# The one-hot blocks of the token table: four operations with broadcast operands for eighteen narrow ones

**Profile.** One profiled execution on the slowest core, in us unless ns is written; L12 is line 12 of the kernel. 1 busy time (PEld: TensorE's weight loads), 2 busy tenths in 40 slices (PEclk: granted clock), 3 DMA queues, 4 the chain that ended last, 5 costly groups with the idle time before them and its releaser, 6 DMA issues. The chain is left out here.

```text
span 2017.7 us, 41406 instructions
## 1 busy us (share of the span) xinstructions
PE 1726.5 (86%) x14532; PEld 1327.7 (66%) x14663; DVE 1451.1 (72%) x3945; ACT 1068.5 (53%) x2650; POOL 1079.7 (54%) x1636
## 2 busy tenths in 40 slices
PE   3345999999999999999999999965799999279997
PEld 3333787788878778878778887754455555137984
DVE  7836878877887887887887788754746666576656
ACT  3323676767766676767666676642022223064443
POOL 3512956876775685696677677300246665164110
PEclk8677999999999999999999999985999999676998
DMA  6692021122022022022112200432358887420100
GB/s 251 244 358 81 2 86 41 47 86 85 2 86 86 2 86 86 3 85 86 42 46 86 86 2 12 139 144 98 105 166 249 251 248 232 140 59 16 39 14 26
DMA packets 74696, 201.96 MB, mean 100 GB/s; under 512 B 9945, under 2 KB 40770, under 8 KB 71170
## 3 DMA queue, kind: packets, MB, share of 16 engines
q1 hardware_dynamic: 61346, 163.70, 23.4%
q0 software_dynamic: 9984, 30.42, 4.9%
q10 hardware_dynamic: 3168, 5.24, 0.7%
HBM read 161.67 MB, written 37.66 MB: 99 GB/s over the span
## 5 line engine op out<-in xcount | busy, mean ns | idle before, releaser
L846 DVE TENSOR_TENSOR att_pT<-att_pT 128x512 bf16<-128x512 f32 (+1 forms) x512 | 321.2, 650 | 179.8 <-ACT att_pT L743 176.6
L605 PE MATMUL att_out<-att_V,att_pT 128*128 128x128 bf16 x5760 | 385.9, 219 | 10.0 <-DVE att_pT L846 8.3
L605 PEld LDWEIGHTS att_out<-att_V,att_pT 128*128 128x128 bf16 x5760 | 349.7, 98 | 37.4 <-DVE att_pT L846 19.7
L743 ACT ACTIVATE att_pT<-att_pT 128x512 bf16<-128x512 f32 (+1 forms) x512 | 277.9, 573 | 175.6 <-PE att_pT L593 175.6
L749 ACT ACTIVATE att_prob<-att_scores,att_negmax 128x512 f32<-128x512 f32 (+1 forms) x512 | 329.8, 654 | 19.9 <-DVE att_negmax L835 17.8
L584 PE MATMUL att_scores<-att_K,att_Q 128*128 128x512 bf16 (+1 forms) x1408 | 296.3, 359 | 6.9 <-issue 0.2
L833 DVE TENSOR_REDUCE att_mx<-att_scores 128x1 f32<-128x512 f32 (+1 forms) x512 | 291.4, 631 | 1.4 <-PE att_scores L584 1.4
L593 PE MATMUL att_pT<-att_ident,att_prob 128*128 128x128 f32 x1920 | 274.3, 274 | 0.0
L584 PEld LDWEIGHTS att_scores<-att_K,att_Q 128*128 128x128 bf16 x1536 | 150.9, 98 | 143.9 <-issue 2.5
L544 PE MATMUL att_aux<-att_wkv,att_kvT 128*128 128x256 bf16 x1440 | 179.6, 274 | 45.7 <-DMA att_kvT<-kv_s 21.1
L593 PEld LDWEIGHTS att_pT<-att_ident,att_prob 128*128 128x128 f32 x1920 | 208.5, 141 | 0.9
(11 more groups left out here) (300 smaller groups left out, 3254.6 us busy)
## 6 DMA issues: line engine op xcount, KB each, us to landing
moe_wa<-in_wa_l SPq DMA_DIRECT2D x80, 480.0 KB
att_kvT<-kv_s SPq DMA_DIRECT2D x16, 1920.0 KB
att_tab<-tab_s SPq DMA_DIRECT2D x16, 960.0 KB
att_wq<-wq_s SPq DMA_DIRECT2D x16, 512.0 KB
att_wo<-wo_s SPq DMA_DIRECT2D x16, 512.0 KB
kv_s<-prep_kvhl SPq DMA_DIRECT2D x4, 1920.0 KB
prep_kv<-in_ctx_l SPq DMA_DIRECT2D x4, 1664.0 KB, 9.3
moe_y<-y_s SPq DMA_DIRECT2D x8, 768.0 KB, 4.8
```

Source lines behind the costliest of these rows:

```text
L605: last = nc.tensor.matmul(out_ps[:, i % 2, :], pT[:, i % 2, a, k, :], V[:, par, k, w, :], start=(k, a, w) == (0, 0, 0), stop=(k, a) == (KT ...
L743: nc.scalar.activation(pT[:, i % 2, 0, 4 * j:4 * j + m, :], pT_ps[j % 2][:, 0:m, :], ACT.Copy).then_inc(s["pt_hi"], 1)
L846: nc.vector.tensor_tensor(pT[:, i % 2, 1, 4 * j:4 * j + m, :], pT_ps[j % 2][:, 0:m, :], pT[:, i % 2, 0, 4 * j:4 * j + m, :], ALU.subtract) ...
```

**Timings so far.**

| | before |
|---|---|
| median of 3 runs | 2014.08 us (2013.75 to 2016.55) |
| the profiled execution | 2019.58 us, span 2017.7 us |
| mean granted TensorE clock | 0.929 |
| busy TensorE / VectorE / ScalarE / GpSimd | 1726.5 / 1451.1 / 1068.5 / 1079.7 us |
| instructions on VectorE | 3945 |

**Task.**

```python
scores = sigmoid(x @ gate_w)                       # 1024 tokens, 32 experts
# the two groups of 8 experts with the highest maximum are masked out, then:
_, selected_experts = top_k(masked_scores, 6)
sort_idx = argsort(selected_experts.ravel())
xs = repeat(x, 6, axis=0)[sort_idx]                # 6144 rows, grouped by expert
g, u = ragged_dot(xs, w_gate, group_sizes), ragged_dot(xs, w_up, group_sizes)
d = ragged_dot(silu(g) * u, w_down, group_sizes)
out = d[argsort(sort_idx)].reshape(T, 6, H)
expert_out = sum(out * weights[..., None], axis=1)
shared = silu(x @ sw_gate) * (x @ sw_up) @ sw_down
return expert_out + shared
```

**Modification.**

`hot` makes the blocks of a token tile by four operations, each over all six choices. The first compares the slot numbers, repeated for each choice, with the tile number of each choice, repeated for each slot, and puts the result into a new float16 buffer. Two products make the two halves of `tile_hot` from it, one with the token number, a scalar of each partition, and one with a new row of six constants, k - 6. The fourth makes `lane_hot`. The two products wait for the first operation. The table of constants is six columns wider.

```diff
@@ -944,7 +944,7 @@
 JOBS = SHARED + NSLOT
 WRING, XRING, YRING = 8, 12, 4
 CONST = {}
-for _name, _width in (("tri", P), ("before", E_ALL), ("upto", E_ALL), ("lane", P), ("slot", NSLOT), ("tokm", TT), ("spare", NSLOT), ("zero", D)):
+for _name, _width in (("tri", P), ("before", E_ALL), ("upto", E_ALL), ("lane", P), ("slot", NSLOT), ("tokm", TT), ("spare", NSLOT), ("turn", TOPK), ("zero", D)):
     CONST[_name] = slice(sum(c.stop - c.start for c in CONST.values()), sum(c.stop - c.start for c in CONST.values()) + _width)
 NCONST = CONST["zero"].stop
 NCAST = CONST["upto"].stop
@@ -1146,6 +1146,7 @@
         v = sc.sb("v", [P, TT, E_ALL])
         first8 = sc.sb("first8", [P, TT, 8])
         slot, tile_no, lane_no = (sc.sb(n, [P, TT, TOPK]) for n in ("slot", "tile_no", "lane_no"))
+        at_tile = sc.sb("at_tile", [P, 2, TOPK, NSLOT], F16)
         lane_hot, tile_hot = sc.sb("lane_hot", [P, 2, TOPK, P], F16), sc.sb("tile_hot", [P, 2, TOPK, 2, NSLOT], F16)
         token_row = sc.sb("token_row", [P, NSLOT], U32)
         result_row, turn_no, spare = sc.sb("result_row", [P, NSLOT], U32), sc.sb("turn_no", [P, NSLOT]), sc.sb("spare", [P, NSLOT])
@@ -1374,11 +1375,13 @@
 
                 def hot(n):
                     wait(dve, s["table_part"], n - 1)
-                    for k in range(TOPK):
-                        V.tensor_scalar(lane_hot[:, n % 2, k, :], const[:, CONST["lane"]], lane_no[:, n, k:k + 1], None, ALU.is_equal)
-                        tok = CONST["tokm"].start + n
-                        V.tensor_scalar(tile_hot[:, n % 2, k, 0, :], const[:, CONST["slot"]], tile_no[:, n, k:k + 1], const[:, tok:tok + 1], ALU.is_equal, ALU.mult)
-                        last = V.tensor_scalar(tile_hot[:, n % 2, k, 1, :], const[:, CONST["slot"]], tile_no[:, n, k:k + 1], float(k - TOPK), ALU.is_equal, ALU.mult)
+                    places, lanes = [P, TOPK, NSLOT], [P, TOPK, P]
+                    hit, tok = at_tile[:, n % 2, :, :], CONST["tokm"].start + n
+                    link(V.tensor_tensor(hit, const[:, CONST["slot"]].unsqueeze(1).to_broadcast(places), tile_no[:, n, :].unsqueeze(2).to_broadcast(places), ALU.is_equal))
+                    V.tensor_scalar(tile_hot[:, n % 2, :, 0, :], hit, const[:, tok:tok + 1], None, ALU.mult)
+                    V.tensor_tensor(tile_hot[:, n % 2, :, 1, :], hit, const[:, CONST["turn"]].unsqueeze(2).to_broadcast(places), ALU.mult)
+                    last = V.tensor_tensor(lane_hot[:, n % 2, :, :], const[:, CONST["lane"]].unsqueeze(1).to_broadcast(lanes),
+                                           lane_no[:, n, :].unsqueeze(2).to_broadcast(lanes), ALU.is_equal)
                     last.then_inc(s["hot"], 1)
 
                 def token_table():
@@ -1944,6 +1947,7 @@
     table[:E_ALL, CONST["upto"]] = np.triu(np.ones((E_ALL, E_ALL), np.float32))
     table[:, CONST["lane"]] = np.arange(P)
     table[:, CONST["slot"]] = np.arange(NSLOT)
+    table[:, CONST["turn"]] = np.arange(TOPK) - TOPK
     table[:, CONST["spare"]] = np.arange(P)[:, None] + P * np.arange(NSLOT)
     table[:, CONST["tokm"]] = np.arange(P)[:, None] + P * np.arange(TT) - EMPTY
     return {
```

**Effect.** The change makes the kernel 0.3% faster.

The account below looks back on a forecast made before the run. VectorE was taken to bound the block stretch: blocks 2.65 us instead of 3.60, period 3.55 instead of 4.50, saving 8 x 0.95 = 7.6 us. So 2,014.1 - 7.6 = 2,006.5 us, range 2,003.0 to 2,011.0.

Parts of the forecast that it names:

- mechanism: VectorE, never idle, bounds the one-hot blocks of eight token tiles; four wide operations cut its block time from 3.60 us.
- 3.55: Forecast period of a token tile: 0.90 + 2.65 us on VectorE, instead of 4.50, still above TensorE's 3.24.
- The first tiles: First table products come while TensorE is still coming out of its wait, so a tile or two may give less.
- 7.6 us: Forecast saving over the eight token tiles, 8 x 0.95 us, expected to reach the kernel's end.
- The step that was mis-sized: Pricing of the four wide block operations on VectorE: 0.66 + 0.56 + 0.56 + 0.87 = 2.65 us a tile.
- The 0.1 us for an operation that the next one waits for: Extra for a chained VectorE operation: the 256-element broadcast comparison is 0.42 us long, against 0.33 unchained.
- Its way to the other side: Innermost repeated operand or strided output halves the wide operations' rate: blocks about 4.9 us a tile, end about 2,024.5 us.
- TensorE's cap: If the float16 product streams faster, TensorE's own 3.24 us a tile caps the saving at 8 x 1.26 = 10 us.
- one to one: After the last tile, token rows, gathers and later stages start earlier by the same amount, so the gain reaches the end.

**Why the prediction was right.**

The forecast was 2,006.5 us, range 2,003.0 to 2,011.0; measured were 2008.28 us. Direction and mechanism held. The size held in part by luck, because errors of 1 to 2 us offset each other. The period came to 3.29 us and not 3.55, which is worth 2.1 us more over eight tiles. The first tiles gave 1.1 us less than the others, which had been named but not priced. And 2.0 us less than the stage lost was seen at the end. So 7.6 us became 6.6.

**The main cause.** VectorE was the bound while the eight token tiles' blocks were made, and the four wide operations made its time for a tile's blocks fall from 3.60 to 2.38 us. The tile's period fell from 4.50 to 3.29 us and the time from the first block operation to the first read of the finished table, called the stage below, from 37.86 to 29.30. With VectorE's time changed in six other ways, the period followed each time by what VectorE's rows had gained or lost. That this time reaches the end is shown most clearly by four more wide operations in each tile, which made the kernel 19.3 us slower than before (14.9 to 24.0).

| kernel | period, us | stage, us | stage against before | end against before (ratio x 2014), us |
|---|---|---|---|---|
| before | 4.50 | 37.86 | | |
| the change | 3.29 | 29.30 | -8.6 | -6.6 (-8.3 to -5.0) |
| with a float32 buffer for the comparison | 3.42 | 30.46 | -7.4 | -6.6 (-9.7 to -3.8) |
| only the slot blocks wide | 3.60 | 31.96 | -5.9 | -6.4 (-8.9 to -4.0) |
| narrow operations on float16 | 4.05 | 34.88 | -3.0 | -2.0 (-4.2 to 0.0) |
| the change and one more wide operation | 4.16 | 35.76 | -2.1 | -3.4 (-5.6 to -1.2) |
| only the lane blocks wide | 4.19 | 35.75 | -2.1 | -0.8 (-2.6 to 1.0) |
| the change and four more | 6.77 | 58.79 | +20.9 | +19.3 (14.9 to 24.0) |

**Why the wide form is shorter.** It handles more elements, not fewer: 3 x 480 + 768 = 2208 a tile against 6 x (128 + 80 + 80) = 1728. But a narrow operation is mostly a fixed cost. When the 18 narrow operations were given a float16 input, those of 128 elements went only from 0.19 to 0.16 us start to start, and the two kinds of 80 elements from 0.24 to 0.21 and from 0.17 to 0.15; a one-source float16 operation of 480 elements takes 0.26. From 128 to 480 elements that is 0.10 us more for 352 elements more, so about 0.12 of the 0.16 us (an estimate from these rows) have nothing to do with the elements. The blocks then still took 3.14 us a tile. Most of the gain is in the slot blocks (0.90 us of period when they alone were wide), because there twelve operations became three, one of them the cheap product of the next paragraph. Six lane operations made into one gave 0.31.

**The step that was mis-sized.** The forecast priced all four wide operations on one line, 1.1 ns an element and 0.05 us fixed, drawn through a one-source operation of 128 elements and a two-source one of 256, and so had the blocks at 2.65 us. Three of the prices held (0.66, 0.56 and 0.87 forecast; 0.69, 0.56 and 0.87 measured), all of them two-source operations. The fourth, the one-source product with float16 in and out, was put at 0.56 us and measured 0.26. With its input in float32 it measured 0.38, so the single source is worth 0.18 of the 0.30 and the type 0.12. The line was drawn through two different kinds of operation. (By the rounded slope and fixed cost 480 and 768 elements would come to 0.58 and 0.89 us; the forecast's 0.56 and 0.87 come from the unrounded starts.) The 0.1 us for an operation that the next one waits for was found by holding a duration, 0.42 us, against a start-to-start time, 0.33, which are not the same measure. The measured extra is 0.13 us, 0.69 against 0.56 for the same length, so that term was nearly right all the same. The forecast had said that this product might be faster and that TensorE would then cap the gain. Its way to the other side, wide operations at half the rate, did not occur: the 768-element comparison took 0.87 us, as priced.

The Trainium skill, "VectorE: DVE Perf Modes", in its section "The perf-mode tier table (the rule you actually need)", gives a `tensor_scalar` four times the base rate on bf16 data in SBUF and twice on float32, and a float32 `tensor_tensor` the base rate. With float16 in place of bf16 the measured order, 0.26, 0.38 and 0.56 us for 480 elements, agrees.

**TensorE's cap.** Its own work was put at 3.24 us a tile, so the period could not go lower. The measured period is 3.29 us, with 0.05 us between TensorE's transposes and its next table products. VectorE has no idle time and is still the bound, by 0.05 us: a product 0.12 us longer made the period 0.12 to 0.13 longer. That TensorE would hold the period if VectorE got faster still is read from the trace and was not tried.

**The first tiles.** The forecast expected a tile or two to give less. Eight tiles at 1.21 us would be 9.7 us, and the stage gave 8.56. In the trace after the change VectorE waits 1.00 us, until 1411.02, for TensorE's transpose, and that is nearly all of the 1.1 us missing. TensorE's granted clock was 0.55 of full just before, most of it at the lower of its two levels (1.2 GHz of 2.4), and its up-projection of a shared job took 2.55 us, against 1.39 in the later tiles. The wait is longer in the kernels whose VectorE needs less for a tile: none before the change and with four more wide operations, 0.28 us with only the lane blocks wide, 0.43 with one more wide operation, 0.54 with the narrow operations on float16, 0.99 with only the slot blocks wide, 1.17 with the float32 buffer. This is the windows view after the change. Its columns are the stretch, its length, the busy time of TensorE, its weight loads, VectorE, ScalarE and GpSimd with the number of instructions, the granted clock, the share of the DMA engines and GB/s:

```profile
1407.00:1410.80 3.80, 3.36 (x12) 2.29 (x13) 2.98 (x6) 0.00 (x0) 0.00 (x0) 0.55 0.82 219
1410.80:1434.00 23.20, 22.84 (x116) 13.71 (x115) 21.05 (x47) 2.54 (x8) 0.00 (x0) 1.00 0.44 152
```

**From the stage to the end.** The forecast took one to one, and that is not shown. Against the kernel before, the intervals of all six other kernels hold the change of their stage; that of the change itself (5.0 to 8.3) just misses its 8.56. And between the change alone and the change with one more wide operation the stage grew by 6.46 us and the end moved by 3.2 only (0.5 to 5.9, an estimate that takes the two intervals as independent). So a part of a shift may be given back later. Where, and how much, stays open. Between the first read of the table and the last add of the experts the single traces differ without regard to the stage: 318.9 us before, 314.5 after, 311.3 with one more wide operation, 319.6 with narrow ones on float16. An effect of 1 to 2 us can't be read from single traces against that, and stays open. The measured end was 1.8 us above the forecast; the stage gave 1.0 us more than forecast and the end 1.0 less (6.6 for 7.6), the rest being the difference between the two medians and the ratio.

**What to carry to other kernels.**

Where an engine without idle time makes many small blocks one by one, one operation over all of them with a repeated operand can win although it handles more elements: count the instructions and their fixed cost first, the elements second. Price each operation from a row of its own kind: one tensor input or two, and which type, can be a factor of two for the same length. Then look at how much idle time the next engine has (here 1.26 us a tile), for that is all that can be gained before that engine is the bound, and here 1.21 of it was.

**What the runs showed of the hardware.**

A one-source operation from SBUF went faster with a narrower input: 480 elements to float16 took 0.38 us start to start from float32 and 0.26 from float16. The two-source comparison of 480 elements did not depend on the output's type: it was 0.65 us long with a float16 output and with a float32 one. An operand repeated along the innermost axis cost nothing that can be seen: a two-source operation of 480 elements took 0.56 us and one of 768 took 0.87, which is 1.04 to 1.08 ns an element and some 0.06 us more. The two-source add of 256 elements, which has no repeated operand and takes 0.33 us from start to start, lies on the same line.

A longer wait on one engine slowed the other beyond the wait. With four more wide operations in a tile, TensorE idled up to 3.5 us ahead of a tile's table products. Its granted clock went up and down: the up-projection took 1.39 us in the tiles at 1431 and 1445 us and 2.63 in those at 1425, 1439 and 1452, and from 1452 us to the end of the stage the granted clock was 0.50, its lower level of 1.2 GHz. These are rows of its timeline in that kernel:

```profile
1444.93 1.39 PE L1279 MATMUL moe_up<-moe_shared_a,moe_h 128*128 128x352 f32 x4
...
1451.28 0.98 PE L1260 MATMUL moe_xt<-moe_tile_hot,moe_lane_hot 128*128 128x160 f16 x6 [3.53 <-DVE moe_lane_hot L1387]
1452.05 2.63 PE L1279 MATMUL moe_up<-moe_shared_a,moe_h 128*128 128x352 f32 x4
...
1458.82 2.63 PE L1279 MATMUL moe_up<-moe_shared_a,moe_h 128*128 128x352 f32 x4
```

And the windows view of the same kernel, for the last two stretches of its stage:

```profile
1440.00:1452.00 12.00, 7.48 (x30) 4.13 (x30) 11.96 (x20) 0.64 (x2) 0.00 (x0) 0.78 0.00 0
1452.00:1465.00 13.00, 12.26 (x30) 6.80 (x29) 8.48 (x18) 0.64 (x2) 0.00 (x0) 0.50 0.00 0
```

From the last tile's first block operation to `token_row` passed 12.4 us (1452.1 to 1464.5), against 6.1 (1428.1 to 1434.2) with the change alone; only 3.48 of the 6.3 us between them are the four operations. The other 2.8 come with TensorE's lower clock, because VectorE's waits for TensorE and for ScalarE behind it grew by 2.7 us (4.45 against 1.72), and they are why that stage came out longer than the sum of its operations. The Trainium skill, "TensorE: Matmul & The Clock Gate", in "Part 1: The HAM clock gate (the "warmup" mystery)", has it that the clock is throttled by default and that activity lifts it. The fall from full clock, with an up-projection of 1.39 us at 1444.93, to 0.50 after the wait of 3.53 us agrees. Across the waits of up to 1.26 us a tile before the change, the clock stayed at full (1.00 from 1414 to 1441 us), so there was no such bonus to be had from closing them:

```profile
1414.00:1441.00 27.00, 19.82 (x99) 11.65 (x97) 27.00 (x129) 2.22 (x7) 0.00 (x0) 1.00 0.37 122
```
